# Two packs of butterfly factors loaded in two transfers each, and a new order of the weight loads

## The chip, the cores and the metric

The program runs on the 8 NeuronCores of one Trainium2 chip. Each core works alone on its own two of the 16 sequences, with its own copy of all weights, and no core sends anything to another. The metric is device time in microseconds, taken for the slowest of the eight cores. The median before the change is 227.32 us of 3 runs (227.13 to 227.61).

The engines of a core run side by side, each through its own list of instructions, and wait for each other on semaphores: PE (matrix products and transposes into PSUM), DVE (vector work), ACT (activation functions and copies), POOL (vector work on arrays in SBUF) and SP, which here only issues DMA transfers.

## The reference

The program is a decoder of two layers over `x` (16 sequences of 112 tokens of 256 features) and a context of 375 tokens per sequence. Everything is float32. Each of six blocks normalises `x` (layernorm) and adds its result to it:

```python
x = x + attn0(ln(x))            # one head of 64, causal
x = x + xattn0(ln(x), ctx)      # 16 heads of 16: own tokens and context, two softmaxes, gated sum
x = x + ffn0(ln(x))             # W_exp, butterfly, gelu, butterfly, W_con
x = x + attn1(ln(x))            # 16 heads, rotary, block mask
x = x + xattn1(ln(x), ctx)      # 16 heads, normalised queries and keys
x = x + ffn1(ln(x))             # gate, up and down products on weights and inputs rounded to 4 bits
```

The change touches the third block, `ffn0`. Its two butterflies have ten stages each over 1024 hidden features:

```python
for stage in range(10):
    s = 2 ** stage
    a, b = the two halves of each pair at distance s
    na = w[stage][..., 0, 0] * a + w[stage][..., 0, 1] * b
    nb = w[stage][..., 1, 0] * a + w[stage][..., 1, 1] * b
```

They depend on weights alone up to the product with the activations, so the kernel folds each butterfly into the weight matrix beside it (`W_exp`, `W_con`) while the earlier blocks run.

## The kernel before, in words

**Loads.** All weights come in packs, one SBUF array and one DMA transfer each (`PACKS`). SP issues them all at the start, in one queue and in a written order (L1743, L1744): `x`, then `first`, `attn`, `ctx`, `xaux`, `xown`, `cross`, `up`, `down`, `fbias`, `rope`, `fp4`. Each has a semaphore (`ld_up` and so on) that stands at 16 once it has landed. `first` and `attn` hold the first attention's weights, `xaux` and `xown` those of the first cross attention (context side and own side), `cross` those of the second. `up` holds, in each of 128 rows, 2056 columns of coefficients for the low seven butterfly stages (`f_low`, 2032 and 24 of padding) and then 2112 more: `W_exp` with its bias, the coefficients of the high three stages, and a bias. `down` holds 2048 columns of low coefficients (`d_low`) and then 2096: `W_con` and the high coefficients.

**Folding the up side.** POOL multiplies the low coefficients into one 128x128 matrix for each of 8 tiles, in six steps (`low`, L1651, semaphore `f_low`). PE multiplies them with `W_exp` (`fold_up`, L440). The high three stages are done by ACT (one product with a coefficient, L929 and L942) and DVE (second product and sum, L1347 and L1356): the first of them from PSUM (`fold_up_first`), the two others between the arrays `f_wexp` and `f_g0`, in two lots of four tiles (`fold_up(j, lot)`). DVE's part of a lot waits for ACT's (`f_op1`), and ACT's next stage for DVE's (`f_op2`). PE then transposes the result (`turn_up`), and `f_expand` uses it.

**Folding the down side.** POOL does the low coefficients in the same way (`low` with `d_low`, L1654) and then the high three stages on `W_con` (`fold_down`, L1677 to L1680: per stage four tensor_tensor over up to 2048 columns). PE multiplies with the low matrices (`fold_down`, L454), and `f_contract` uses it.

**The order of the work** is written out by hand for each engine. What matters here:

- POOL: two memsets, the bias of the first attention (`a_xb`, after `ld_attn`), `f_low` (after `ld_up`), the bias of the cross attention (`x_xb`, for each of two sequences, after `ld_xown` and after DVE's second norm of that sequence), `d_low` (after `ld_down`), a sum of two biases (L1720, after `ld_fbias`), `fold_down`, a memset of ones in `V` (`c_ones`, L1701, after PE's last weighted sum of the first sequence, L410), and then the rounding of the last block's weights.
- DVE, in the cross attention: norms (L1204), maxima of the scores (L1274), copies of transposed probabilities (L1287), and between them `fold_up_first`. At the end of the first sequence comes `factors("x", 0)`, which multiplies the denominators with the gate (L1295), inverts them (L1302) and copies them out to `wide` (L1304), and right behind it `fold_up(1, 0)` and `fold_up(1, 1)` (L1356):

```python
x_turned(1, 1)
factors("x", 0)
fold_up(1, 0)
fold_up(1, 1)
x_maxima(1, 3)
```

- PE waits for `ld_xown` ahead of `x_project` (L365), for `f_low` ahead of the first `fold_up`, and for `ld_cross` ahead of the first matmul with `cross`, behind the scores of the second sequence. ACT and DVE wait for `ld_xown` too, each behind the norms.

Of the kernel before, what the change touches and what calls it, by code (L numbers as in the profile page):

```python
# [48 lines left out]
NLOW = NHT * sum(2 << k for k in range(LOW))  # L49
# [13 lines left out]
    "cross": (("c_wq", KD * D), ("c_wk", KD * D), ("c_wv", KD * D)),  # L63
    "fp4": (("m_gu", 2 * FF // 128 * D), ("m_wd", KD * FF)),
}


def bcast(ap, dim, n):
# [51 lines left out]
def build(nc, a, out):  # L120
    with ExitStack() as ctx:
# [3 lines left out]
        s = Sems(nc, ctx)  # L125
# [5 lines left out]
        pack, col = {}, {}  # L131
# [17 lines left out]
        rope = col["rope"].rearrange("p (w d) -> p w d", w=2)  # L149
# [132 lines left out]
        def tensor(pe):  # L282
            ring, pairs = [0], [0]

            def take(name):

                bank = RING[ring[0] % 2]
                ring[0] += 1
                pe.wait_ge(*bk.emptied(bank, name))
                return bank  # L290
# [144 lines left out]
            def fold_up(t):  # L435
                if t == 0:
                    pe.wait_ge(s("f_low"), LOW - 1)
                    pe.wait_ge(s("ld_up"), 16)
                bank = take(f"f_g{t}")
                pe.matmul(PS[:, bank, 0:D + 1], f_lowM[:, t, :], f_wexp[:, t, :], start=True, stop=True).then_inc(*bk.full(f"f_g{t}"))  # L440

# [246 lines left out]
            x_project(1)  # L688
            x_scores(0, 0)
            fold_up(0)  # L690
            fold_up(1)
            x_scores(0, 1)
            context_keys("x", x_wka, 0, 1)
            fold_up(2)
            fold_up(3)
            x_scores(0, 2)
# [941 lines left out]
        def gpsimd(gp):  # L1638
            def low(name, coef, work, up):


                at, old = 2 * NHT, coef[:, 0:2 * NHT].rearrange("p (t n) -> p t n", t=NHT)
                for i in range(1, LOW):
                    n = 1 << i
                    new = work[:, (i % 2) * 1024:(i % 2) * 1024 + 2 * n * NHT].rearrange("p (t n) -> p t n", t=NHT)
                    c = coef[:, at:at + 2 * n * NHT]
                    at += 2 * n * NHT
                    if i > 1:
                        gp.wait_ge(s(name), i - 1)
                    if up:  # L1650
                        gp.tensor_tensor(new.rearrange("p t (r j) -> p t r j", r=2), bcast(old, 2, 2),  # L1651
                                         c.rearrange("p (t r j) -> p t r j", t=NHT, r=2), ALU.mult).then_inc(s(name), 1)
                    else:
                        gp.tensor_tensor(new.rearrange("p t (n c) -> p t n c", c=2), bcast(old, 3, 2),  # L1654
                                         c.rearrange("p (t n c) -> p t n c", t=NHT, c=2), ALU.mult).then_inc(s(name), 1)
                    old = new

            def bias(sem, n, b, ap):

                gp.wait_ge(s("n_xn%d" % b), n + 1)  # L1660
                gp.tensor_tensor(X[:, b, :], X[:, b, :], ap[0:T, :], ALU.add).then_inc(s(sem), 1)

            def fold_down(j):

                step = 1 << (HIGH - 1 - j)
                old, new = (d_wcon, d_w1) if j % 2 == 0 else (d_w1, d_wcon)

                def split(ap):
                    return ap.rearrange("p (i c n) d -> p i c n d", c=2, n=step)

                def weight(c):
                    return bcast(d_highc[:, HIGH - 1 - j, :, c], 2, D)

                if j > 0:
                    gp.wait_ge(s("d_folded"), 4 * j)
                for c in range(2):
                    gp.tensor_tensor(split(d_part)[:, :, c], split(old)[:, :, 1 - c], split(weight(1))[:, :, c], ALU.mult).then_inc(s("d_folded"), 1)  # L1677
                gp.tensor_tensor(new[:], old[:], weight(0), ALU.mult).then_inc(s("d_folded"), 1)
                gp.wait_ge(s("d_folded"), 4 * j + 3)
                gp.tensor_tensor(new[:], new[:], d_part, ALU.add).then_inc(s("d_folded"), 1)  # L1680
# [28 lines left out]
            gp.wait_ge(s("ld_attn"), 16)  # L1709
            for b in range(NB):  # L1710
                bias("a_xb", 0, b, col["a_bo"])
            gp.wait_ge(s("ld_up"), 16)
            low("f_low", col["f_low"], f_lowA, True)
            gp.wait_ge(s("ld_xown"), 16)
            for b in range(NB):
                bias("x_xb", 1, b, col["x_bo"])
            gp.wait_ge(s("ld_down"), 16)
            low("d_low", col["d_low"], d_lowA, False)
            gp.wait_ge(s("ld_fbias"), 16)
            gp.tensor_tensor(col["f_bo"], col["f_bo"], col["f_bd"], ALU.add).then_inc(s("f_bias"), 1)  # L1720
            gp.wait_ge(s("d_low"), LOW - 1)
            for j in range(HIGH):
                fold_down(j)
            gp.wait_ge(s("f_bias"), 1)
# [13 lines left out]


        def sync(sp):  # L1740
            for b in range(NB):
                sp.dma_start(X[:, b, :], a["x"][b]).then_inc(s("ld_x%d" % b), 16)
            for name in ("first", "attn", "ctx", "xaux", "xown", "cross", "up", "down", "fbias", "rope", "fp4"):  # L1743
                sp.dma_start(pack[name][:], a[name]).then_inc(s("ld_" + name), 16)  # L1744
            for b in range(NB):
                sp.wait_ge(*bk.done(f"m_o{b}"))
                sp.dma_start(out[b], X[:, b, :]).then_inc(s("stored"), 16)
            sp.wait_ge(s("stored"), 16 * NB)
# [15 lines left out]
        @block.gpsimd  # L1764
        def _(gp):
            gpsimd(gp)

        @block.sync
        def _(sp):
            sync(sp)  # L1770
# [122 lines left out]
```

## Time and profile before

| | us |
|---|---|
| median of 3 runs | 227.32 |
| lowest, highest | 227.13, 227.61 |
| the profiled execution | 227.95 |
| its span on the slowest core (core 0) | 226.2 |
| spans of the eight cores | 223.0 to 226.2 |
| busy on core 0: PE, DVE, ACT, POOL | 183.4, 149.3, 112.3, 102.1 |

The span of a core goes from its first to its last instruction; the device time holds the span of the slowest core and something around it. Times in a timeline count from the start of that core's span. The granted clock is TensorE's clock as a share of 2.4 GHz: 1.00 is the full level, 0.50 the lower one of 1.2 GHz, and values between are means over a stretch with both. In a timeline, square brackets at the end of a row give the idle time of the engine ahead of it and what ended it; rows without them follow their engine's work before without a wait that counts. An instruction's duration includes any time in which it has begun and is held up.

The page's own shares are for core 0. Other cores can be read in the same way, and the sections below use cores 0, 2 and 5.

### The profile page before, as it was taken

The page shows a single profiled execution, that of the slowest core. Times are in us where ns is not written, and L with a number is a line of the kernel's source. Part 1 is how long each engine was busy: PE and PEld are TensorE (multiplying, and loading weights), DVE is VectorE, ACT ScalarE, POOL GpSimd, SP SyncE. Part 2 cuts the span into 40 slices and gives each one's busy share as a digit, 9 for nine tenths or more (in the row PEclk, how much of TensorE's full clock was granted, in tenths as well). Part 3 has the DMA queues.
Part 4 walks back from the last instruction along what each step waited for, and adds up shares of the span by engine and source line. Part 5 has one row for each costly group of instructions (what it writes and reads, how often), then busy time and mean ns, then how long its engine had stood idle before and what let it go on. Part 6 is the DMA issues. An engine that isn't in the chain of part 4 may idle for free.

```text
span 226.2 us, 3833 instructions; the slowest of 8 cores (223.0 to 226.2 us)
## 1 busy us (share of the span) xinstructions
PE 183.4 (81%) x1382; PEld 120.4 (53%) x1382; DVE 149.3 (66%) x317; ACT 112.3 (50%) x361; POOL 102.1 (45%) x72
## 2 busy tenths in 40 slices
PE   0798968799996049868999987798999999897693
PEld 0664743455654034637978654466664565454352
DVE  2223553887879999999766774567555234789970
ACT  3333218566658075353933755635736577542301
POOL 9300199999999602196763910003800610004720
PEclk9999999999999857999999999889999999999889
DMA  6999999000000000000000000000000000000000
GB/s 129 309 338 331 332 353 331 39 0 3 0 3 0 0 1 0 3 0 1 3 1 3 0 0 0 3 0 1 3 0 0 4 0 3 0 3 0 0 13 27
DMA packets 2258, 12.66 MB, mean 56 GB/s; under 512 B 256, under 2 KB 960, under 8 KB 1600
## 3 DMA queue, kind: packets, MB, share of 16 engines
q1 hardware_dynamic: 2096, 12.21, 16.7%
q8 instruction: 11, 0.18, 0.3%
q10 hardware_dynamic: 144, 0.21, 0.3%
q14 instruction: 7, 0.06, 0.1%
HBM read 12.19 MB, written 0.23 MB: 55 GB/s over the span
## 4 chain that ended last, share of the span: by engine, by line
PE 46%; DVE 21%; ACT 10%; DMA 10%; issue 6%; POOL 4%; SPq 2%; ACTq 0%; DVEq 0%; POOLq 0%
DMA pk_up<-up 10%; PE PS L569 5%; PE PS L394 4%; PE PS L657 3%; PE PS L475 3%; PE PS L465 3%; ACT P L916 3%; DVE negmax L1274 3%; PE PS L536 3%; PE PS L585 3%; PE PS L410 2%; POOL f_lowA L1651 2%; PE PS L384 2%; DVE PT L1287 2%; PE PS L431 2%
## 5 line engine op out<-in xcount | busy, mean ns | idle before, releaser
L916 ACT ACTIVATE P<-PS,negmax 112x112 f32<-112x112 f32 x64 | 28.7, 461 | 15.0 <-DVE negmax L1274 9.9
L1690 POOL TENSOR_TENSOR pk_xown<-pk_xown 128x704 f32<-128x704 f32 x6 | 10.1, 1676 | 50.6 <-DVE pk_xown L1452 50.6
L394 PE MATMUL PS<-pk_base,P 112*125 112x112 f32 x128 | 18.5, 285 | 4.8 <-issue 1.6
L394 PEld LDWEIGHTS PS<-pk_base,P 112*125 112x125 f32 x128 | 15.5, 188 | 11.9 <-issue 4.7
L1274 DVE TENSOR_REDUCE negmax<-PS 112x2 f32<-112x224 f32 (+1 forms) x32 | 19.7, 656 | 1.9 <-PE PS L384 1.9
L1287 DVE COPY PT<-PS 125x448 f32<-125x448 f32 x32 | 18.5, 614 | 2.2 <-PE PS L394 2.2
L384 PE MATMUL PS<-K,Q 64*112 64x487 f32 x64 | 18.1, 642 | 0.7 <-ACT P L916 0.6
L1688 POOL TENSOR_TENSOR pk_xown<-pk_fp,m_sc 128x704 f32<-128x704 f32 x6 | 8.4, 1399 | 14.6 <-DVE m_sc L1445 14.3
L274 POOL TENSOR_TENSOR K<-K,V 112x352 f32<-112x352 f32 x3 | 2.7, 889 | 25.8 <-DVE V L1424 25.8
L1015 ACT ACTIVATE PT<-PS 125x896 f32<-125x896 f32 x12 | 10.8, 914 | 4.9 <-PE PS L569 4.9
L916 ACT ACTIVATION_READ_ACCUMULATOR P<-PS,negmax 112x1 f32 x64 | 13.1, 204 | 0.0
L569 PE MATMUL PS<-Q,c_K 64*125 64x448 f32 x48 | 11.4, 574 | 0.0
L304 PE MATMUL PS<-pk_base,xn 112*128 112x112 f32 x20 | 4.1, 299 | 8.1 <-DMA pk_first<-first 6.8
L873 ACT ACTIVATE xnT<-PS 128x224 f32<-128x224 f32 x12 | 4.3, 357 | 12.5 <-PE PS L304 9.8
L1692 POOL TENSOR_TENSOR pk_xown<-pk_xown 128x704 f32<-128x704 f32 x6 | 10.1, 1685 | 0.5
L635 PE MATMUL PS<-pk_up,xnT 128*112 128x352 f32 x32 | 9.8, 459 | 0.0
L423 PE MATMUL PS<-pk_base,wide 112*128 112x112 f32 x12 | 2.4, 318 | 8.8 <-DVE PT L1287 8.8
L867 ACT ACTIVATE logvar<-meanvar,eps 112x1 f32<-112x1 f32 x12 | 3.5, 292 | 12.0 <-DVE meanvar L1198 12.0
L1680 POOL TENSOR_TENSOR d_w<-d_w,pk_down 128x2048 f32<-128x2048 f32 x2 | 9.0, 4514 | 0.2
L657 PE MATMUL PS<-pk_down,d_lowA 128*112 128x256 f32 (+1 forms) x24 | 7.8, 476 | 1.3 <-ACT d_lowA L1045 0.8
L1390 DVE TENSOR_REDUCE negmax<-PS 112x4 f32<-112x448 f32 x8 | 4.9, 622 | 6.1 <-PE PS L509 6.1
L977 ACT ACTIVATE pk_up<-PS,negmax 112x112 f32<-112x112 f32 x24 | 8.2, 365 | 1.5 <-DVE negmax L1390 1.5
(210 smaller groups left out, 475.4 us busy)
## 6 DMA issues: line engine op xcount, KB each, us to landing
pk_fp<-fp SPq DMA_DIRECT2D x1, 2112.0 KB, 34.4
pk_up<-up SPq DMA_DIRECT2D x1, 2084.0 KB, 21.9
pk_down<-down SPq DMA_DIRECT2D x1, 2072.0 KB, 27.5
pk_xown<-xown SPq DMA_DIRECT2D x1, 1282.0 KB, 13.1
pk_rope<-rope SPq DMA_DIRECT2D x1, 1024.0 KB, 29.0
pk_cross<-cross SPq DMA_DIRECT2D x1, 768.0 KB, 14.7
pk_ctx<-ctx SPq DMA_DIRECT2D x1, 750.0 KB, 8.0
pk_xaux<-xaux SPq DMA_DIRECT2D x1, 649.0 KB, 9.8
```

Source lines behind the costliest of these rows:

```text
L384: last = pe.matmul(PS[0:T, bank + i, 0:T + TC], Q[strip(i), b, u // 2, masked(u % 2, j), :], K[strip(i), b, u // 2, :], start=True, stop=True)
L394: last = pe.transpose(PS[0:KT, bank, t * T:(t + 1) * T], P[:, g % 2 + 2 * i, t * KT:(t + 1) * KT], ident[0:T, 0:T])
L569: last = pe.matmul(PS[0:KT, bank + i, 0:R * T], c_K[strip(i), b, m, t * KT:(t + 1) * KT], Q[strip(i), b, m].rearrange("p c t -> p (c t)"), ...
L635: last = pe.matmul(PS[0:T, bank + gu, 0:FH], xnT[:, k, tokens(b)], m_wgu[:, k, gu * FF + h * FH:gu * FF + (h + 1) * FH], start=k == 0, sto ...
L657: last = pe.matmul(PS[0:T, SUMS[b], 0:D], hqT[b][0:n, t, :], m_wdT[0:n, t, :], start=t == 0, stop=t == NTD - 1)
L916: last = act.activation(P[:, r, at:at + n], PS[0:T, bk.at(name) + i, lo:lo + n], ACT.Exp, bias=negmax[:, b, u, r, w:w + 1], accum_out=den[ ...
L1015: act.activation(PT[0:KT, at:at + 2, :], PS[0:KT, bk.at(name):bk.at(name) + 2, 0:R * T], ACT.Exp).then_inc(*bk.read(name))
L1274: last = v.tensor_reduce(negmax[:, b, u, g % 2::2, w], PS[0:T, bank:bank + 2, lo:hi], AX.X, ALU.max, negate=True)
L1287: v.tensor_copy(tiles, PS[0:KT, bk.at(name), 0:(NK + 1) * T].rearrange("p (t q) -> p t q", q=T)).then_inc(*bk.read(name))
L1680: gp.tensor_tensor(new[:], new[:], d_part, ALU.add).then_inc(s("d_folded"), 1)
L1690: gp.tensor_tensor(xr, xr, magic, ALU.add).then_inc(s("m_rounded"), 1)
L1692: gp.tensor_tensor(xr, xr, magic, ALU.subtract).then_inc(s("m_rounded"), 1)
```

## The change

`up` and `down` are loaded in two transfers each, cut behind the low coefficients (`SPLIT`: 2056 and 2048 columns), each part with a semaphore of its own. The order of the queue is now `first`, `attn`, `ctx`, `xaux`, `up` low (1028 KB), `xown`, `up` rest (1056 KB), `down` low (1024 KB), `down` rest (1048 KB), `fbias`, `cross`, `rope`, `fp4`. POOL's two `low` wait for the first parts, PE's `fold_up` for the rest of `up`, and POOL waits for the rest of `down` ahead of `fold_down`. No instruction of the other engines changes, nor does their order.

```diff
+SPLIT = {"up": NLOW + 24, "down": NLOW + 16}
...
             def fold_up(t):
                 if t == 0:
                     pe.wait_ge(s("f_low"), LOW - 1)
-                    pe.wait_ge(s("ld_up"), 16)
+                    pe.wait_ge(s("ld_up_rest"), 16)
...
-            gp.wait_ge(s("ld_up"), 16)
+            gp.wait_ge(s("ld_up_low"), 16)
             low("f_low", col["f_low"], f_lowA, True)
             gp.wait_ge(s("ld_xown"), 16)
             for b in range(NB):
                 bias("x_xb", 1, b, col["x_bo"])
-            gp.wait_ge(s("ld_down"), 16)
+            gp.wait_ge(s("ld_down_low"), 16)
             low("d_low", col["d_low"], d_lowA, False)
             gp.wait_ge(s("ld_fbias"), 16)
             gp.tensor_tensor(col["f_bo"], col["f_bo"], col["f_bd"], ALU.add).then_inc(s("f_bias"), 1)
             gp.wait_ge(s("d_low"), LOW - 1)
+            gp.wait_ge(s("ld_down_rest"), 16)
             for j in range(HIGH):
                 fold_down(j)
...
-            for name in ("first", "attn", "ctx", "xaux", "xown", "cross", "up", "down", "fbias", "rope", "fp4"):
-                sp.dma_start(pack[name][:], a[name]).then_inc(s("ld_" + name), 16)
+            for name in ("first", "attn", "ctx", "xaux", "up", "xown", "up", "down", "down", "fbias", "cross", "rope", "fp4"):
+                if name in SPLIT and name not in begun:
+                    begun.add(name)
+                    sp.dma_start(pack[name][:, 0:SPLIT[name]], a[name][:, 0:SPLIT[name]]).then_inc(s(f"ld_{name}_low"), 16)
+                elif name in SPLIT:
+                    sp.dma_start(pack[name][:, SPLIT[name]:], a[name][:, SPLIT[name]:]).then_inc(s(f"ld_{name}_rest"), 16)
+                else:
+                    sp.dma_start(pack[name][:], a[name]).then_inc(s("ld_" + name), 16)
```

## Rows read from the trace of the kernel before

**Rows 1.** Spans of cores: us from first to last instruction, mean granted clock.

```profile
core 0: 226.2 us, clock 0.962
...
core 2: 223.4 us, clock 0.977
...
core 5: 225.7 us, clock 0.955
```

**Rows 2.** Timeline of core 5, DVE: start us, us, engine, line, operation, out<-in.

```profile
23.32 0.41 DVE L1204 TENSOR_SCALAR xn<-X,meanvar,rstd 112x256 f32<-112x256 f32 x1 [0.62 <-ACT rstd L869]
...
28.16 0.41 DVE L1204 TENSOR_SCALAR xn<-X,meanvar,rstd 112x256 f32<-112x256 f32 x1 [0.35 <-ACT rstd L869]
...
70.69 0.18 DVE L1295 TENSOR_TENSOR den<-den,x_gate 112x32 f32<-112x32 f32 x1
...
71.30 5.05 DVE L1304 COPY wide<-den 112x512 f32<-112x512 f32 x1
...
76.27 3.24 DVE L1356 SCALAR_TENSOR_TENSOR f_g<-pk_up 128x257 f32<-128x257 f32 x8
```

**Rows 3.** Timeline of core 5, POOL.

```profile
26.32 0.24 POOL L1651 TENSOR_TENSOR f_lowA<-pk_up 128x32 f32<-128x32 f32 x1 [16.72 <-DMA pk_up<-up]
...
33.45 0.25 POOL L1654 TENSOR_TENSOR d_lowA<-pk_down 128x32 f32<-128x32 f32 x1
...
38.75 0.73 POOL L1720 TENSOR_TENSOR pk_fbias<-pk_fbias 128x256 f32<-128x256 f32 x1
...
70.86 4.53 POOL L1680 TENSOR_TENSOR d_w<-d_w,pk_down 128x2048 f32<-128x2048 f32 x1
...
75.31 0.75 POOL L1701 MEMSET V<- 125x768 f32 x1
```

**Rows 4.** Timeline of core 5, PE and ACT.

```profile
34.46 1.14 PE L440 MATMUL PS<-pk_up,f_lowA 128*128 128x257 f32 x4
...
71.45 3.31 ACT L942 ACTIVATE pk_up<-pk_up 128x257 f32<-128x257 f32 x8
...
72.69 0.97 PE L410 MATMUL PS<-PT,V 125*32 125x112 f32 x32
```

**Rows 5.** Timeline of core 0, PE, POOL and DVE.

```profile
24.06 1.94 PE L365 MATMUL PS<-xnT,pk_xown 128*128 128x112 f32 x16
...
33.12 1.14 PE L440 MATMUL PS<-pk_up,f_lowA 128*128 128x257 f32 x4 [1.72 <-POOL f_lowA L1651]
...
34.39 0.25 POOL L1654 TENSOR_TENSOR d_lowA<-pk_down 128x32 f32<-128x32 f32 x1
...
71.78 4.51 POOL L1680 TENSOR_TENSOR d_w<-d_w,pk_down 128x2048 f32<-128x2048 f32 x1
...
69.35 2.40 DVE L1295 TENSOR_TENSOR den<-den,x_gate 112x32 f32<-112x32 f32 x1
...
77.17 3.24 DVE L1356 SCALAR_TENSOR_TENSOR f_g<-pk_up 128x257 f32<-128x257 f32 x8
```

**Rows 6.** Timeline of core 2, ACT and DVE.

```profile
72.08 3.31 ACT L942 ACTIVATE pk_up<-pk_up 128x257 f32<-128x257 f32 x8
...
75.83 3.24 DVE L1356 SCALAR_TENSOR_TENSOR f_g<-pk_up 128x257 f32<-128x257 f32 x8
```

**Rows 7.** DMA of core 0: rate by slice of 5.65 us, issue, time to landing, chain.

```profile
GB/s 129 309 338 331 332 353 331 39 0 3 0 3 0 0 1 0 3 0 1 3 1 3 0 0 0 3 0 1 3 0 0 4 0 3 0 3 0 0 13 27
...
3.52 0.46 SPq L1744 DMA_DIRECT2D pk_xown<-xown  x1
...
pk_xown<-xown SPq DMA_DIRECT2D x1, 1282.0 KB, 13.1
...
5.34 21.92 DMA pk_up<-up
```

**Rows 8.** Windows of core 5: us, busy us (instructions) of PE, PEld, DVE, ACT, POOL, clock, DMA.

```profile
135.00:140.00 5.00, 3.42 (x25) 2.07 (x25) 3.15 (x7) 2.38 (x12) 0.00 (x0) 0.86 0.00 0
...
140.00:145.00 5.00, 4.92 (x28) 2.71 (x26) 0.66 (x2) 2.18 (x13) 0.00 (x0) 0.80 0.01 3
```

More of the change, by code:

```diff
@@ L1740, in sync @@
         def sync(sp):
+            begun = set()
             for b in range(NB):
                 sp.dma_start(X[:, b, :], a["x"][b]).then_inc(s("ld_x%d" % b), 16)
-            for name in ("first", "attn", "ctx", "xaux", "xown", "cross", "up", "down", "fbias", "rope", "fp4"):
-                sp.dma_start(pack[name][:], a[name]).then_inc(s("ld_" + name), 16)
+            for name in ("first", "attn", "ctx", "xaux", "up", "xown", "up", "down", "down", "fbias", "cross", "rope", "fp4"):
[6 more added lines that the diff above has]
+                    sp.dma_start(pack[name][:], a[name]).then_inc(s("ld_" + name), 16)
             for b in range(NB):
```

## The prediction

> **What bounds the kernel now.** I read the spans of the cores first. The slowest, core 0, has 226.2 us and core 5 has 225.7, while core 2, with a higher mean clock, has 223.4 [rows 1]. The metric is the slowest core, so each step has to be followed on several cores.
>
> Then the chain of waits of core 0: its longest single piece is the 21.92 us transfer of `up`, issued at 5.34 and landed at 27.26 [rows 7]. POOL works through `f_low` behind it, and PE waits 1.72 us for that at the first `fold_up` matmul, at 33.12 [rows 5]. On core 5 the same matmul, at 34.46, waits for nothing [rows 4]: a wait that the slowest core shows and others don't is not worth its length in the metric.
>
> The wait that all of them show comes later, in the timelines of POOL and DVE. POOL runs one unbroken queue: `f_low` from 26.32, two additions, `d_low` from 33.45, the bias at 38.75, then the folds of `fold_down`, of which the last (L1680) runs from 70.86 to 75.39 [rows 3]. DVE reaches `factors("x", 0)` at 70.69. Its copy to `wide` (L1304) has its inputs at 71.30 and lasts 5.05 us, to 76.35: it ends 0.3 us after POOL's memset (75.31 to 76.06), which follows the last fold without a gap [rows 2, 3]. No semaphore lies between the two; DVE's copy simply doesn't run beside POOL's instruction. Core 0 has the same at another point: there it is the tensor_tensor L1295 that lasts 2.40 us from 69.35, and what follows starts at 77.17, 0.88 us after the fold's end at 76.29; on core 5 it is 76.27, also 0.88 after [rows 2, 3, 5]. So the end of `fold_down` sets when DVE goes on, whatever PE did before, and from there the chain runs through DVE and ACT. That end hangs on when `d_low` starts, and with it on the landing of `up`.
>
> **The transfers.** Within the six full slices of 5.65 us the queue moves 309 to 353 GB/s, mean 332 [rows 7]. Before, `xown` lands at 3.52 + 13.1 = 16.62; from there to `up`'s landing the queue carries 768 + 2084 KB (2.92 MB) in 10.64 us, 274 GB/s, the slowest stretch. I take 332 and keep 274 as the other end.
> - `up`'s first part (1028 KB) now lands where `xown` did, less the 254 KB by which it is smaller: about 15.8.
> - `xown` is put back by 1028 KB: 3.2 (3.8) us, to 19.8 (20.4). Its first matmul starts at 24.06 on core 0 [rows 5]: 3.6 us of cover, after which each us costs one.
> - `down`'s first part ends 256 KB further on in the queue than `up` did: 0.8 (1.0) us after the old landing of `up`, 28.2 on core 0, and on core 5, where POOL was released at 26.32 [rows 3], 27.3 at the latest. `down`'s rest is 3.2 (3.9) us behind it, 31.2 on core 5, and the biases 32.2.
> - `up`'s rest lies before `down`'s first part, so before 27.3; PE needs it at 34.46.
> - Two more issues on SP cost two slots like the 0.46 us one [rows 7]. The queue is 10 us and more ahead of them, and SP has nothing after them until the output. Cross attention's weights land by 35; in PE's order they are needed only behind the matmuls at 72.69 [rows 4]. The packs behind them keep their place.
>
> **POOL, on core 5.** `f_low` and the two additions took 33.45 - 26.32 = 7.13 us, so from 15.8 `f_low` is through before 23.0. The second addition still needs the second norm on DVE, which ends at 28.16 + 0.41 = 28.57 [rows 2]; with one addition, as long as the bias (0.73), POOL is at `d_low` at 29.3, and the landing at 27.3 is not the limit. `d_low` takes 38.75 - 33.45 = 5.30 us, to 34.6, behind the landings of `down`'s rest and the biases, so the new waits in front of the bias and of `fold_down` cost nothing; the first would have to be 2.4 us later. Everything from `d_low` on moves by 33.45 - 29.3 = 4.1 us (3.5 if the additions take their time twice), and the last fold ends at 75.39 - 4.1 = 71.3.
>
> **DVE and ACT, on core 5.** DVE comes at 70.69 as before, waits until 71.3 and needs 0.2 for L1295, 0.4 up to the copy and at most the 0.88 seen before: 72.8 at the latest. What is late next is ACT: DVE's first fold (L1356, eight in 3.24 us) uses what ACT's L942 makes, eight in 3.31 us from 71.45 in two lots of four [rows 2, 4]. The lots end at 73.1 and 74.76; DVE's second lot follows at 74.8 and ends at 76.4. So of POOL's 4.1 us at most 79.51 - 76.4 = 3.1 come through.
>
> The memset now falls elsewhere: it waits for the PE matmuls that end at 72.69 + 0.97 = 73.66 and lasts 0.75, so it lies on DVE's folds. No row shows such a fold beside a memset. Bounds: 0, and 0.75 if it is held for all of it. The nearest row is the copy that ended 0.3 after the memset [rows 2, 3]; with one or two of the four folds done before, I take 0.55. Then the gain on core 5 is 2.55 us.
>
> A rule of the Trainium skill goes against that 0.55. The page "SBUF — State Buffer", section "Who interferes with whom", says that a DVE instruction with two SBUF inputs contends with a GpSimd instruction that reads SBUF, not with one that only writes. The fold reads two SBUF arrays and a memset only writes; the held copy agrees with the page's other rule, for copies, and says nothing on this one. By it the 0.55 is gone.
>
> **The other cores.** Core 2 ended its folds at 75.83 + 3.24 = 79.07, and ACT's second lot there ends at 72.08 + 3.31 = 75.39; with half of 3.24 and 0.55 that gives 77.55: 1.5 us gained, 223.4 to 221.9 [rows 1, 6]. On core 0 `d_low` starts at 28.2 instead of 34.39, 6.2 us earlier, and DVE arrives at 69.35 - 1.72 = 67.6; the last fold ends at 76.29 - 6.2 = 70.1, L1295, L1302 and the copy (held by the memset) bring DVE to 71.7 instead of 77.17: 5.5 us, 226.2 to 220.7.
>
> **The sum.** Slowest is now core 5: 225.7 - 2.55 = 223.15. The profiled execution took 227.95 us with a span of 226.2, 1.75 around it; 223.15 + 1.75 = 224.9. It is 0.63 above the median of 227.32, so in terms of the median 224.3. In short: span + 1.12.
>
> **What core 5 has lost to the clock.** Its granted clock is 0.86 and 0.80 of 2.4 GHz in the two windows from 135 to 145, thus partly the 1.2 GHz level, after a stretch in which PE was busy for 3.42 of 5 us [rows 8]. Against core 2 its folds start 0.44 us later (76.27, 75.83), and it ends 2.3 later: its falls cost 1.9 us. I leave such a fall in the sum, as some core has had one in a time of this size. Without any, core 2 sets the end: 221.9, 223.0 us. With the same fall on core 2: 223.8, 224.9.
>
> **Rivals.**
> - The memset doesn't hold the folds (the mechanism that the page's rule would mean): core 5 at 222.6, 223.7 us. Chance 0.17.
> - No core has a fall: 223.0, or 222.4 with the case above. For it: most of the work after 80 us only moves as a whole. Against: two of the three cores shown have a lowered mean clock. Chance 0.10.
> - The first norm is held. `f_low` now runs from 15.8 under DVE's norm at 23.32 [rows 2]. If `up`'s first part lands at 19 or later, POOL is in the way; price, as for the tensor_tensor L1295 on core 0, up to 2.40 us: 226.7. Against: it would take 3 us more than the rates give. Chance 0.05, a fifth of it within 0.2%.
> - POOL's queue doesn't move, as `down`'s first part lands only after 33: 227.3. Against: the slowest rate gives 28.2. Chance 0.06.
> - Slower: the clock takes it back. All work after the folds shifts by 1.5 to 5.5 us and meets the clock's falls with other pauses. The place is the stage from 135 us on, where PE was idle for a third of a window before the fall. Core 5 without falls would stand at 221.25; with three times its 1.9 at 226.95, 228.1 us. It decides from 5.4 us of falls in one core on. For it: those of core 5 came in a stage that the change doesn't touch. Against: none of the cores shown lost that much. Chance 0.09.
>
> **How the numbers follow.** Forecast 224.3, chance 0.53, own range 223.0 to 225.5 (no fall; a fall on core 2; bounds of the memset). With the first three rivals the range goes from 222.3 to 226.5, which leaves out about 0.18. A measurement here tells some 0.2%, 0.45 us, from no change: faster 0.53 + 0.17 + 0.10 + 0.04 = 0.84, same 0.06 + 0.01 = 0.07, slower 0.09.
>
> **What would show it.** In the profile of the changed kernel: POOL's first `f_low` at about 16; `d_low` at 28 to 30, right behind the second addition or the landing; the last L1680 ending at 70 to 71.5; L1304 below 1 us on cores like 5; the first L1356 right behind ACT's first lot; PE's first `fold_up` waiting on no core. I would be wrong if `f_low` starts after 19, if the folds end later than 78, or if the gain at the folds is there and the end has not moved: then the clock column after 80 us has the answer.

## The result, and the profile after

The changed kernel took 225.17 us, the median of five runs (224.72 to 225.59); the kernel before took 227.32 beside it. The ratio is 0.989, with a 95% interval of 0.9856 to 0.9924. Forecast was 224.3, with a range from 222.3 to 226.5. In the profiled execution (224.94 us) die 1 ran at a lower clock than die 0; the slowest span of the other four runs is 222.9 to 223.8 us, so its 223.1 is not special.

Spans of cores, as in [rows 1]:

```profile
core 0: 222.8 us, clock 0.969
...
core 2: 219.1 us, clock 0.961
...
core 5: 223.1 us, clock 0.962
```

Core 5 is the slowest now, beside core 4 (223.1 too). Its span is 2.6 us shorter than before. The timeline of its POOL, as in [rows 3]:

```profile
15.85 0.25 POOL L1654 TENSOR_TENSOR f_lowA<-pk_up 128x32 f32<-128x32 f32 x1 [6.99 <-DMA pk_up<-up]
...
28.91 0.73 POOL L1664 TENSOR_TENSOR X<-X,pk_xown 112x256 f32<-112x256 f32 x1 [4.05 <-DVE xn L1207]
29.60 0.24 POOL L1657 TENSOR_TENSOR d_lowA<-pk_down 128x32 f32<-128x32 f32 x1
...
66.96 4.52 POOL L1683 TENSOR_TENSOR d_w<-d_w,pk_down 128x2048 f32<-128x2048 f32 x1
74.12 0.74 POOL L1704 MEMSET V<- 125x768 f32 x1 [2.63 <-PE PS L413]
```

`f_low` starts 10.5 us earlier, but most of that turns into waits for the two norms. What reaches `d_low` is 3.85 us (33.45 to 29.60), and the last fold ends at 71.48 instead of 75.39. `d_low` follows the second addition, not its load. DVE and ACT of core 5, as in [rows 2, 4]:

```profile
23.59 0.41 DVE L1207 TENSOR_SCALAR xn<-X,meanvar,rstd 112x256 f32<-112x256 f32 x1 [0.63 <-ACT rstd L872]
...
71.00 0.53 DVE L1298 TENSOR_TENSOR den<-den,x_gate 112x32 f32<-112x32 f32 x1
...
71.95 0.43 DVE L1307 COPY wide<-den 112x512 f32<-112x512 f32 x1
73.49 3.28 DVE L1359 SCALAR_TENSOR_TENSOR f_g<-pk_up 128x257 f32<-128x257 f32 x8 [1.11 <-ACT pk_up L945]
```

```profile
71.74 3.31 ACT L945 ACTIVATE pk_up<-pk_up 128x257 f32<-128x257 f32 x8
```

The copy to `wide` needs 0.43 us where it needed 5.05. Ahead of the folds stands a wait that the kernel before doesn't have: 1.11 us for ACT's L945. The folds end at 76.77 instead of 79.51. The transfers on core 0, as in [rows 7]:

```profile
GB/s 118 313 329 344 318 352 352 68 0 3 0 3 0 0 1 0 3 0 4 0 4 0 0 0 3 0 0 1 0 3 0 4 0 3 0 0 3 0 17 24
...
pk_xown<-xown SPq DMA_DIRECT2D x1, 1282.0 KB, 15.6
...
pk_up<-up SPq DMA_DIRECT2D x1, 1028.0 KB, 12.6
```

**One number per core.** The folds' start less the start of the core's first norm of cross attention (L1204, now L1207) tells whether anything besides the chain from that norm sets the folds. Span less folds' start is what comes behind them. Both differences are worked out from the timelines and the spans:

| core | before: norm, folds | difference | rest | after: norm, folds | difference | rest |
|---|---|---|---|---|---|---|
| 0 | 20.20, 77.17 | 56.97 | 149.0 | 23.66, 73.55 | 49.89 | 149.2 |
| 1 | 23.52, 75.73 | 52.21 | 147.5 | 22.61, 72.48 | 49.87 | 146.7 |
| 2 | 23.95, 75.83 | 51.88 | 147.6 | 20.27, 70.14 | 49.87 | 149.0 |
| 3 | 23.69, 76.31 | 52.62 | 147.4 | 20.60, 70.80 | 50.20 | 147.5 |
| 4 | 23.57, 76.06 | 52.49 | 147.4 | 23.55, 73.44 | 49.89 | 149.7 |
| 5 | 23.32, 76.27 | 52.95 | 149.4 | 23.59, 73.49 | 49.90 | 149.6 |
| 6 | 20.33, 76.99 | 56.66 | 146.6 | 20.77, 70.67 | 49.90 | 148.9 |
| 7 | 23.63, 75.57 | 51.94 | 147.4 | 22.61, 72.53 | 49.92 | 149.0 |

Before, the folds started between 75.6 and 77.2 on every core, even where the norm was over 3 us earlier: POOL set them. After, all cores but one have 49.87 to 49.92: POOL no longer sets them, and each core keeps its early or late start.

The right column is less pleasant: the rest was 149.0 or more on two cores before, and is 148.9 or more on six after (on seven in a second profile of the changed kernel). Windows of core 5 and core 1 (columns as in [rows 8]) show where:

```profile
130.00:135.00 5.00, 3.87 (x30) 2.86 (x30) 3.21 (x9) 0.86 (x3) 0.00 (x0) 1.00 0.00 0
135.00:140.00 5.00, 4.55 (x17) 2.16 (x16) 1.15 (x3) 3.06 (x17) 0.00 (x0) 0.66 0.01 3
```

```profile
135.00:140.00 5.00, 4.09 (x28) 2.44 (x26) 1.49 (x3) 3.71 (x22) 0.00 (x0) 1.00 0.02 3
```

Core 5 has a granted clock of 0.66 there, partly the 1.2 GHz level, and does 17 matmuls; core 1 does 28.

### The profile page after: what moved, and what is told of

The parts are those of the page before. It is cut to its first block, busy times and chain, and to the rows that moved or that the text cites. A ratio compares the mean times of both kernels' runs of the same rounds, so it can differ in the third digit from the quotient of the medians.

```text
span 223.1 us, 3836 instructions; the slowest of 8 cores (218.3 to 223.1 us)
## 1 busy us (share of the span) xinstructions
PE 188.8 (85%) x1382; PEld 122.7 (55%) x1382; DVE 142.7 (64%) x317; ACT 112.7 (51%) x361; POOL 102.2 (46%) x72
## 4 chain that ended last, share of the span: by engine, by line
PE 61%; DVE 17%; ACT 14%; issue 4%; DMA 1%; POOL 1%; ACTq 0%; DVEq 0%
PE PS L572 5%; ACT P L919 5%; PE PS L397 4%; PE PS L660 3%; PE PS L320 3%; PE PS L478 3%; PE PS L468 3%; PE PS L387 3%; PE PS L313 3%; PE PS L413 3%; PE PS L588 3%; DVE negmax L1277 3%; PE PS L539 3%; ACT pk_up L945 2%; PE PS L434 2%
## 5 line engine op out<-in xcount | busy, mean ns | idle before, releaser
L387 PE MATMUL PS<-K,Q 64*112 64x487 f32 x64 | 18.9, 669 | 0.8 <-ACT P L919 0.6
L307 PE MATMUL PS<-pk_base,xn 112*128 112x112 f32 x20 | 4.1, 300 | 7.5 <-DVE xn L1207 6.5
L1683 POOL TENSOR_TENSOR d_w<-d_w,pk_down 128x2048 f32<-128x2048 f32 x2 | 9.0, 4516 | 0.2
L1697 POOL TENSOR_TENSOR pk_fp<-pk_xown,m_sc 128x704 f32<-128x704 f32 x6 | 8.3, 1386 | 0.5
## 6 DMA issues: line engine op xcount, KB each, us to landing
pk_xown<-xown SPq DMA_DIRECT2D x1, 1282.0 KB, 15.8
pk_down<-down SPq DMA_DIRECT2D x1, 1024.0 KB, 20.3
```

The source lines that it names most:

```text
L387: last = pe.matmul(PS[0:T, bank + i, 0:T + TC], Q[strip(i), b, u // 2, masked(u % 2, j), :], K[strip(i), b, u // 2, :], start=True, stop=True)
```

## The experiments

Each ratio is to runs of the kernel before on the same chip. Theory A is the prediction's: DVE's operations in `factors` don't run beside POOL's `fold_down`, so its end counts. "The folds" of `f_g` are DVE's; "POOL's last fold" is the last instruction of `fold_down`.

**GpSimd's work made shorter in the kernel before.**

```
-            for j in range(HIGH):
+            for j in range(HIGH - 1):
                 fold_down(j)
```

The third of POOL's three `fold_down` stages is left out, some 12 us of its work, and the result lacks it. (TensorE waits for the smaller count.)

> The kernel before, with the second of GpSimd's three fold_down stages left out (11.9 us of GpSimd's work; the down factor that comes out is not the right one). Loads, f_low and d_low stay where they were before. Theory A (the gain of the change comes from GpSimd's last fold ending earlier, so that VectorE's reciprocal and broadcast copy in factors aren't held beside it): the last fold ends near 63.4 us instead of 75.4 on core 5, the broadcast copy takes about 0.4 us instead of 5, the first SCALAR_TENSOR_TENSOR of the fold_up stages on f_g starts near 73.5 us, held by ScalarE alone, and the time falls to 225.2 us (224.8 to 225.6), as the changed kernel's. Theory B (it comes from the up factor being ready early for TensorE): nothing of that is changed here, so the time stays at 227.3.

Measured: 0.9864 of the kernel before (0.9833 to 0.9895), as much as the change brings. Core 4, the slowest, POOL and then DVE:

```profile
59.30 4.53 POOL L1680 TENSOR_TENSOR pk_down<-pk_down 128x2048 f32<-128x2048 f32 x1
```

```profile
72.31 0.43 DVE L1304 COPY wide<-den 112x512 f32<-112x512 f32 x1
74.20 3.27 DVE L1356 SCALAR_TENSOR_TENSOR f_g<-pk_up 128x257 f32<-128x257 f32 x8 [1.47 <-ACT pk_up L942]
```

Not a transfer is moved, POOL is through at 63.8, the copy is short, and ACT is what DVE waits for. Theory A holds, and an early `f_low` isn't needed for the gain.

**Early f_low kept, d_low made late.**

```
             gp.wait_ge(s("ld_down_low"), 16)
+            gp.wait_ge(s("ld_rope"), 16)
             low("d_low", col["d_low"], d_lowA, False)
```

> The changed kernel, but GpSimd's d_low also waits for the rope load, which lands near 36.2 us, so f_low is as early as in the changed kernel and the folds of the down factor are later than in the kernel before. Theory A: d_low starts at 36.2 us, the last fold ends near 78.1 us, the broadcast copy in factors ends with it (its one instruction takes 6 to 7 us), the folds of f_g start near 78.5 us on every core, and the time is 229.5 to 230.5. Theory B (early f_low is what pays): the time stays near 225.2.

Measured: 1.0058 (1.0028 to 1.0089), slower than the kernel before, though `f_low` starts at 16.7 on core 0. Theory B falls. But the expected picture was too simple. The rope load landed later than I took (`d_low` at 37.6 on core 0, 38.3 on core 2), and the folds of f_g start anywhere from 70.7 to 80.8. Core 0, POOL and DVE, then core 2, DVE:

```profile
71.33 3.61 POOL L1681 TENSOR_TENSOR d_w<-pk_down 128x2048 f32<-128x2048 f32 x1
75.02 7.74 POOL L1683 TENSOR_TENSOR d_w<-d_w,pk_down 128x2048 f32<-128x2048 f32 x1
```

```profile
71.84 3.38 DVE L1307 COPY wide<-den 112x512 f32<-112x512 f32 x1
75.14 3.25 DVE L1359 SCALAR_TENSOR_TENSOR f_g<-pk_up 128x257 f32<-128x257 f32 x8
```

```profile
70.66 12.24 DVE L1359 SCALAR_TENSOR_TENSOR f_g<-pk_up 128x257 f32<-128x257 f32 x8 [0.17 <-ACT pk_up L945]
```

The copy ends at 75.22, just after the end of POOL's L1681 (74.94), not with the last fold. Then the eight folds go through at full pace, and it is POOL's L1683 that takes 7.74 instead of 4.5: 3.2 us longer, what DVE's folds took. On core 2 it is DVE's folds that are stretched, from 3.3 to 12.24. So the hold is from instruction to instruction and goes either way. The Trainium skill's page "SBUF — State Buffer", section "Who interferes with whom", says of VectorE's 2-port modes that whoever issues first gets the shared pair of ports for the whole instruction, and that the order of issue decides who blocks. Core 0's copy and core 2 agree with it: the copy waits for the L1681 that began before it, and core 2's first three folds last 1.87, 3.8 and 4.7 us, each until just after the POOL instruction that began before it ends. Core 0's eight folds don't follow from it: L1683 begins at 75.02, ahead of the first of them, and yet all eight go through before it ends. That difference is seen here and not explained.

**Only the cross load moved, both packs whole.**

```
-            ... "xown", "cross", "up", "down", "fbias", "rope" ...
+            ... "xown", "up", "down", "fbias", "cross", "rope" ...
```

> The kernel before with one edit: the load of cross attention's weights is issued behind that of the biases, and both factor packs stay whole, one transfer each. The up pack lands some 2 us earlier (near 24 us), f_low ends near 29.7, the two bias additions follow, d_low starts near 31.1 and the last fold ends near 73.0 on core 5. Theory A with ScalarE as the next limit (ScalarE's fold_up activations end their first half at 73.4 whatever GpSimd does): the copy ends near 73.1, the folds of f_g start at 73.4 to 73.8, and the time is 225.2 to 225.6, as good as with the split. Rival (the gain grows with how early d_low starts, 33.45 before, 31.1 here, 29.6 after): 60% of the gain, 226.0.

Measured: 0.9895 (0.9858 to 0.9932). Core 5, POOL, then DVE:

```profile
31.62 0.24 POOL L1654 TENSOR_TENSOR d_lowA<-pk_down 128x32 f32<-128x32 f32 x1
...
68.98 4.51 POOL L1680 TENSOR_TENSOR d_w<-d_w,pk_down 128x2048 f32<-128x2048 f32 x1
```

```profile
71.45 2.09 DVE L1295 TENSOR_TENSOR den<-den,x_gate 112x32 f32<-112x32 f32 x1
...
74.31 3.26 DVE L1356 SCALAR_TENSOR_TENSOR f_g<-pk_up 128x257 f32<-128x257 f32 x8
```

In the time it is as good as the whole change, as far as the interval tells; the rival's 226.0 us, a ratio of 0.994, lies outside it. The mechanism is not the expected one: POOL still sets the folds (DVE's L1295 is held until 73.54, POOL's last instruction ends at 73.49). They start at 73.7 to 74.9 on the eight cores, all later than the latest core of the first profile after the change (73.55), and the time doesn't show it.

**Only the split, cross load at its old place.**

```
-            ... "up", "xown", "up", "down", "down", "fbias", "cross", "rope" ...
+            ... "up", "xown", "cross", "up", "down", "down", "fbias", "rope" ...
```

> The changed kernel once more, beside the others of this group. All theories: 0.989 of the time of the kernel before (225.2 where that is 227.3); the folds of f_g start at 70 to 73.6 us, on the cores whose first norm of cross attention is at 23.6 us at 73.5, on those with that norm at 20.3 to 20.8 near 70.5.

> The changed kernel with cross attention's weights back at their old place, ahead of the up pack's second part, so that only the split and the early low part of the up pack are left of the change. The low part of the down pack lands some 2.3 us later (near 28.5 us on core 5), still ahead of the second norm's bias addition that GpSimd does first (28.9 us), so d_low starts at 29.6 as in the changed kernel; the second part lands near 31.6, before the folds want it at 35.6. Theory A: no more than 0.2% from the changed kernel, folds of f_g at 73.5 on the cores that are late; on early cores d_low waits for its load until 28.5 instead of 27, which costs them 1.5 us on GpSimd, beside what ScalarE holds anyway. Rival (the place of the cross load is what pays, the split nothing): back to 227.3, or at least half of the gain lost.

Measured: the changed kernel 0.9885 (0.9863 to 0.9907), the split alone 0.9872 (0.9852 to 0.9892). On core 0 `d_low` starts at 29.67 and the folds at 73.51, as expected; on core 7, with its norm at 19.83, `d_low` waits 3.40 us for its load; its folds start at 72.73, still ahead of the other cores, so only an early core pays. So each half of the change alone gives the whole gain, as far as these intervals tell.

**ACT's share taken away.** Of ACT's L945 in stage 1, the first four go behind `fold_up_first(2)`, the others behind `x_exponentials(1, 1)`:

```
             fold_up_first(2)
+            fold_up(1, 0)
...
             x_exponentials(1, 1)
+            fold_up(1, 1)
             x_exponentials(1, 2)
-            fold_up(1, 0)
-            fold_up(1, 1)
             fold_up(2, 0)
```

> The changed kernel, with ScalarE's two groups of fold_up activations of stage 1 put into earlier idle stretches of ScalarE (first group behind fold_up_first(2), near 55 us, the second behind the exponentials (1,1), near 68 us), where each takes 1.65 us and the idle time there is 1.8 us. Theory C (after the change ScalarE's 3.31 us at 71.7 are what the folds wait for): the folds of f_g start at 72.4 to 72.6 us on core 5 instead of 73.5, right behind the broadcast copy, and the time falls by 0.8 to 1.1 us, to 224.1 to 224.4. Rival (another wait is as late: the maxima or TensorE's scores behind the folds, or the clock): the folds start earlier, but the time stays at 225.2.

> The changed kernel with ScalarE's two earlier groups of fold_up activations, once more, beside the two others of this group: 0.978 of the kernel before, folds of f_g right behind the broadcast copy at 71 to 72.7 us.

Measured: 0.9781 (0.9739 to 0.9822), and in a later group 0.9804 (0.9779 to 0.9828). Core 5, ACT, then DVE:

```profile
53.39 1.70 ACT L945 ACTIVATE pk_up<-pk_up 128x257 f32<-128x257 f32 x4
...
66.85 1.71 ACT L945 ACTIVATE pk_up<-pk_up 128x257 f32<-128x257 f32 x4
```

```profile
70.83 0.43 DVE L1307 COPY wide<-den 112x512 f32<-112x512 f32 x1
71.17 3.26 DVE L1359 SCALAR_TENSOR_TENSOR f_g<-pk_up 128x257 f32<-128x257 f32 x8
```

The folds follow the copy without a wait, and folds less norm falls from 49.9 to 48.74 on six of eight cores: 1.16 us, about as expected. By the ratios the time gains about twice that (some 1.8 to 2.5 us), more than was expected: fewer cores then have the long rest (in the first of these profiles four with 148.4 to 149.8, four with 147.4 to 147.6).

**Is the split worth nothing, then?** The cross load moved alone, with ACT's share earlier (the two edits above together, on the kernel before).

> The kernel before with cross attention's weights loaded behind the biases, both factor packs whole (as in the run with that edit alone), and ScalarE's two groups of fold_up activations earlier. Theory A with C (what the folds of f_g wait for is the later of GpSimd's fold and ScalarE's activations, and the split was worth nothing in the time only because ScalarE came last): GpSimd's last fold still ends near 73.5 us, the folds of f_g start at 73.7 to 74.9 as without the earlier activations, and the time stays at 0.989 of the kernel before; the split is then worth 1% where ScalarE is out of the way. Rival (the split is worth nothing in any case): 0.978 to 0.980.

Measured: 0.9891 (0.987 to 0.9913), against 0.9804 for the changed kernel with the same edit on the same chip. Core 4, POOL, then DVE:

```profile
68.59 4.51 POOL L1680 TENSOR_TENSOR d_w<-d_w,pk_down 128x2048 f32<-128x2048 f32 x1
```

```profile
73.92 3.26 DVE L1356 SCALAR_TENSOR_TENSOR f_g<-pk_up 128x257 f32<-128x257 f32 x8
```

POOL's last fold ends at 73.10, and on the eight cores the folds of `f_g` start at 73.4 to 74.8, about where they did without ACT's edit. The intervals don't touch: 224.91 against 223.43 us, so the split with the early low part of `up` is worth 1.5 us once ACT isn't last. That it was worth nothing in the time before that edit is no property of the split.

**The late start of some cores.** Zeros on TensorE while it waits for its first loads:

```
+            pe.wait_ge(s("warm"), 1)
+            for i in range(12):
+                pe.matmul(PS[0:T, 7, 0:T], part[:, 0:T], part[:, T:2 * T], start=True, stop=True)
             pe.wait_ge(s("ld_base"), 16)
```

> The changed kernel with 12 matrix products of zeros on TensorE from about 1 us to 6.3 us, while it waits for its first loads (their result is overwritten; VectorE clears their operands). Theory D (what is left between the slowest cores and the others comes from TensorE running at 1.2 GHz until 19.5 us on some cores, and until 11.5 us on others): TensorE is at 2.4 GHz before the first projections on every core, the first norm of cross attention is at 20 us or earlier on all cores and not at 23.6, held there by f_low for 1 to 2.2 us, the folds of f_g start at 70 to 71 us on all eight, the slowest span falls from 223.1 to 219.5 to 220.5, and the time to 0.974 to 0.979 of the kernel before (221.3 to 222.5). Rival (the time gained early is lost again at the folds or by later falls of the clock): the norms are early, the time within 0.2% of the changed kernel's.

> The changed kernel with both the zeros on TensorE and ScalarE's earlier fold_up activations of stage 1. Theories C and D together: the folds of f_g start right behind the broadcast copy, at 69 to 70 us on all cores, and the time is 0.969 to 0.975 of the kernel before (220.3 to 221.6). Where GpSimd's last fold ends near 69 us, it is the limit again, and only some 0.5 us of the 1.1 us that the earlier activations gave is left. Rival: no faster than the kernel with ScalarE's earlier activations alone (0.978 of the kernel before).

Measured: 0.9886 (0.9861 to 0.9911), and with ACT's edit 0.9786 (0.9758 to 0.9814): no gain in either. The norms stand at 20.03 on one core and 22.1 to 24.8 on the others. Core 2, PE, then its windows:

```profile
1.15 4.07 PE L666 MATMUL PS<-part 128*112 128x112 f32 x24 [1.15 <-DVE part L1479]
6.92 0.57 PE L307 MATMUL PS<-pk_base,xn 112*128 112x112 f32 x4 [1.69 <-DMA pk_first<-first]
7.75 1.75 PE L330 MATMUL PS<-xnT,pk_first 128*64 128x112 f32 x8 [0.26 <-ACT xnT L879]
```

```profile
5.00:10.00 5.00, 3.05 (x18) 2.42 (x17) 1.68 (x6) 1.79 (x8) 2.35 (x3) 0.77 0.89 272
10.00:15.00 5.00, 5.00 (x21) 4.10 (x21) 0.50 (x2) 1.16 (x5) 0.00 (x0) 0.50 0.97 305
```

On core 2 the zeros bring the full clock (L307: 0.57 us, against 0.98 without them), PE is then idle for 1.69 us, and the granted clock is 0.50 behind it: the L330 products take 1.75 us again, as in the kernel without zeros. Cores 6 and 7 show the same fall, behind waits of 2.50 and 2.22 us. On cores 0 and 5 the zeros don't bring it at all: L307 still takes 0.98 right behind them. On cores 1, 3 and 4 the L330 products take 0.98. So the wait was only one of two reasons why 12 products did not help.

With 16 products instead of 12, and ACT's edit:

> The changed kernel with ScalarE's earlier activations and 16 products of zeros on TensorE at the start instead of 12, so that they last until 6 to 8 us, without the idle 1.7 us ahead of the first load's work in which TensorE fell back on most cores with 12. Theory D in its second form (it is this gap that gave the clock back): the first norm is at 20 to 21 us on at least six cores, held there 1 to 2 us by f_low, the folds of f_g start at 69.5 to 70.5 us there, and the time is 0.970 to 0.974 of the kernel before. Rival (the clock falls in the first projections whatever runs ahead of them, or is lost later): the first norms stay at 22.3 to 24.2 us, and the time at 0.978 to 0.982.

Measured: 0.977 (0.9747 to 0.9793), 222.21 us against 223.43 with ACT's edit alone; the two intervals overlap by 0.0014, so a gain of 1.2 us from the zeros is likely but not shown. On all eight cores the L330 products now take 0.98 us. The norms stand between: 19.56 to 23.31, neither of the two expectations. Core 5, PE, then the window from 15 us:

```profile
13.35 2.07 PE L320 MATMUL PS<-pk_xaux,pk_ctx 128*125 128x256 f32 x4 [2.56 <-DMA pk_xaux<-xaux]
```

```profile
15.00:20.00 5.00, 5.00 (x13) 2.43 (x13) 0.92 (x4) 0.79 (x5) 3.19 (x6) 0.55 0.95 332
```

Behind the next wait, 2.56 us for `xaux`, the granted clock is 0.55 again, though PE is busy throughout the window. It is the fastest kernel here, and better than the changed one beyond the intervals.

## Why the prediction was right or wrong

- **Transfers and POOL's queue: right.** `f_low` at 15.85 (15.8), `xown` landed at 3.98 + 15.8 = 19.8 on core 5 (19.8), `d_low` at 29.60 (29.3) behind the second addition, last fold ended at 71.48 (71.3).
- **DVE's hold: right,** and the run with two folds shows it as the cause. Too narrow was "the end of `fold_down` sets when DVE goes on": the late `d_low` shows that DVE also gets in between two of POOL's instructions, and can hold POOL. The kernel before showed the first of these already. Core 0's L1295 went through at 71.75, between POOL's L1678, which ended at 71.70, and the last L1680 (71.78 [rows 5]); it was the copy behind it that was held, until just after POOL's last fold (76.29) and memset (76.96):

```profile
72.17 5.08 DVE L1304 COPY wide<-den 112x512 f32<-112x512 f32 x1
```

- **ACT is late next: right.** Folds at 73.49 (73.1); ACT's L945 started 0.29 us later than in the row used, with the norm 0.27 later.
- **The memset's 0.55: wrong.** It lies on the folds as foreseen (74.12 to 74.86), and eight of them take 3.28 us there, against 3.24 [rows 2]; 0.04 at most was the right size. The Trainium skill's rule in "SBUF — State Buffer", section "Who interferes with whom", held: a GpSimd instruction that only writes doesn't stand in the way of a fold that reads two arrays. With the later ACT the two misses nearly cancel, by luck: the folds end at 76.77, forecast 76.95.
- **PE's first `fold_up` waits on no core: right.** On core 0 it starts at 34.80 without a wait (1.72 before [rows 5]).
- **Core 0 to 220.7: wrong** (222.8). The step took its early norm (20.20) for the core's own. Which cores start late changes from run to run: 0 and 6 were early before, 2, 3 and 6 after, 6 alone in the changed kernel's second profile. Core 2 came out at 219.1 (221.9) for the same reason. The slowest span was forecast rightly because some core started late in every profile of the two kernels; that it was core 5 again is luck.
- **The sum: right as a span, wrong in its last line.** Core 5 was forecast at 223.15 and had 223.1; 223.15 + 1.75 = 224.9 answers to 224.94 profiled and to 225.17. The 0.63 taken off "in terms of the median" was the mis-sized term of the sum: the time is 1.8 to 1.9 above the slowest span in each of the five runs, and the profiled execution before was simply one with a slower core. The true size is 0.
- **The first norm is held: happened, harmlessly.** On cores 2, 3 and 6 the norm takes 1.72, 2.14 and 1.15 us instead of 0.41. The condition given (a landing after 19 us) was wrong: `f_low` runs from 16 to 22, and a core with its norm at 20.3 meets it. TensorE takes the result up (L307) only 1.9 us after the norm's start, behind a wait for ACT, so the 1.72 and 1.15 us cost nothing; core 3's 2.14 us is what L307 waits for there, and its difference is 50.20 instead of 49.9. These cores are not the slowest.
- **The clock takes it back: in part.** I kept core 5's fall in the sum, and its rest stayed (149.4, 149.6). But four cores (2, 4, 6 and 7) that had no such fall got one; core 4 gained 2.6 us at the folds and 0.4 at the end. Had the rest stayed at 147.5, the slowest core would have ended near 221. So part of the gain that the folds show went there, not 5.4 us on one core as that rival wanted.

## What to carry to other kernels

Find the wait that every core shows, follow it to the engine that ends it, and ask at once what is second: here the folds still waited 1.1 us for ACT, and one reorder of ACT's queue was worth about as much time as the loads' whole rearrangement. When two halves of a change each give all of the gain, test them again with the next limit out of the way. Add the time around the span to the slowest span, and don't correct it by how the profiled run happened to stand to the median.

## What the runs showed of the hardware

- The rest behind the folds comes in steps. In the first profile after the change every core has a lowered granted clock somewhere between 70 and 90 us and again behind 200. The rest is 146.7 and 147.5 on the two cores without a fall near 95 or 135, 148.9 to 149.2 with one of the two, and 149.6 to 149.7 with both (a granted clock of 0.66 or 0.67 in one window of 5 us, or lowered in two neighbouring ones). In the six profiles without ACT's edit (the changed kernel twice, each half of the change, two folds, the 12 zeros) 37 of 48 cores have 148.9 or more; in the five with it, 10 of 40; in the kernel before, 2 of 8. Nine of those ten have no fall near 95 or 135 but a clock of 0.50 to 0.65 in the window from 85. That the earlier start of ACT's share changes where the clock falls is seen, not explained; it was not tried apart.
- At the start, the granted clock of the changed kernel reads 1.00 on core 5, in the window from 5 to 10 us, while L330 takes 1.75 us for eight; with 16 zeros ahead L330 takes 0.98 us. The fall after a wait does show in that column (0.77, 0.50), the slow start doesn't: for it the durations have to be compared.
